# The shared expert's float32 products as three float32r products of split operands, with the next block's router ahead of the down products

**Profiler page.** How to read it: one execution, slowest core, us unless ns; L and a number is a source line. 1 busy time by engine, 2 the same in 40 slices (tenths; PEclk the granted TensorE clock), 3 DMA queues, 4 the chain that set the end, 5 groups by cost and what they waited for, 6 DMA issues and landing times.

```text
span 4165.4 us, 79245 instructions
## 1 busy us (share of the span) xinstructions
PE 3571.0 (86%) x22400; PEld 1846.2 (44%) x22400; DVE 2544.2 (61%) x5861; ACT 1999.9 (48%) x4384; POOL 1604.4 (39%) x1991
## 2 busy tenths in 40 slices
PE   8999999945546999899898898989889898898997
PEld 5555555533322444444444344444444444344443
DVE  3444444432215777677777777777677777677775
ACT  2333333311102656565565655656565565555665
POOL 1111111146645444444454444444443443444431
PEclk9999999967767999999999999999999999999999
DMA  3222222246642232232223222232222222222221
GB/s 111 91 91 91 91 88 88 81 144 147 150 89 66 51 84 65 61 73 57 77 55 80 69 62 74 54 80 65 63 70 56 80 52 79 69 61 73 55 72 45
DMA packets 273933, 323.59 MB, mean 78 GB/s; under 512 B 81520, under 2 KB 198000, under 8 KB 273280
## 3 DMA queue, kind: packets, MB, share of 16 engines
q1 hardware_dynamic: 214112, 219.98, 19.0%
q0 software_dynamic: 54816, 81.91, 8.8%
q10 hardware_dynamic: 4608, 16.78, 1.0%
HBM read 115.44 MB, written 83.92 MB: 48 GB/s over the span
## 4 chain that ended last, share of the span: by engine, by line
PE 48%; DVE 9%; issue 7%; ACT 5%; SPq 1%; ACTq 0%; DVEq 0%; POOL 0%; DMA 0%; POOLq 0%
PE ps_o L1310 14%; PE ps_m L1278 11%; PE ps_s L1297 10%; PE ps_x L1252 5%; DVE mx L1143 5%; ACT probs L1088 3%; PE ps_m L1281 2%; PE ps_s L1300 2%; PE ps_x L1324 2%; PE ps_x L1266 2%; DVE s_d L1184 1%; DVE mx L1148 1%; ACT gate L1062 1%; DVE s_d L1188 1%; ACT L1062 0%
## 5 line engine op out<-in xcount | busy, mean ns | idle before, releaser
L1143 DVE TENSOR_REDUCE mx<-ps_m 128x1 f32<-128x512 f32 (+3 forms) x3072 | 1551.3, 551 | 680.2 <-PE ps_m L1281 464.7
L1088 ACT ACTIVATE probs<-ps_s 128x512 f32<-128x512 f32 (+3 forms) x3072 | 1302.2, 494 | 642.5 <-PE ps_s L1300 467.6
L1297 PE MATMUL ps_s<-qs,ks 99*128 99x512 bf16 (+3 forms) x3072 | 892.4, 337 | 159.8 <-ACT probs L1088 113.9
L1278 PE MATMUL ps_m<-ks,qs 96*128 96x512 bf16 (+3 forms) x3072 | 933.5, 335 | 34.3 <-DVE mx L1143 25.3
L1310 PE MATMUL ps_o<-probs,v 128*32 128x512 f32 (+3 forms) x6144 | 666.4, 506 | 0.1
L1297 PEld LDWEIGHTS ps_s<-qs,ks 99*128 99x128 bf16 x3072 | 287.7, 99 | 653.2 <-ACT probs L1088 381.0
L1278 PEld LDWEIGHTS ps_m<-ks,qs 96*128 96x128 bf16 x3072 | 297.2, 99 | 543.7 <-DVE mx L1143 378.2
L388 PE MATMUL ps_gu<-xnT,w_gu 128*128 128x512 f32 x1024 | 453.9, 599 | 10.9 <-DVE act L314 10.9
L1281 PE MATMUL ps_m<-mask_qk,ident_bf 128*128 128x128 bf16 x2048 | 449.9, 224 | 0.0
L1300 PE MATMUL ps_s<-mask_kq,ident_bf 128*128 128x128 bf16 x2048 | 425.0, 222 | 0.0
L990 POOL DMA_DIRECT2D oT<-o_norm x512 | 244.3, 485 | 271.8 <-DVE o_norm L1176 252.2
(11 more groups left out here) (111 smaller groups left out, 3921.6 us busy)
## 6 DMA issues: line engine op xcount, KB each, us to landing
qs<-part SPq DMA_DIRECT2D x1280, 32.0 KB, 2.0
ks<-part SPq DMA_DIRECT2D x1280, 32.0 KB, 2.0
x_t<-in_L_attn_x_dram SPq DMA_DIRECT2D x32, 512.0 KB, 4.2
table_dram<-xn SPq DMA_DIRECT2D x32, 512.0 KB, 3.0
xnT_dram<-xnT ACTq DMA_DIRECT2D x32, 512.0 KB, 2.8
y_dram<-y_t POOLq DMA_DIRECT2D x32, 512.0 KB, 3.4
e_w_gu<-fn_expert_gate_up_w_dram SPq DMA_DIRECT2D x64, 256.0 KB, 2.9
xT<-xnT_dram SPq DMA_DIRECT2D x32, 512.0 KB, 3.9
```

Of the source, the lines that this page charges most:

```text
L1088: act.activation(probs[:, u % 2, h, 0:w], ps_s[:, (u * GH + h) % NBUF, 0:w], ACT.Exp, scale=HD ** -0.5).then_inc(p_done, 1)
L1143: dve.tensor_reduce(mx[:, kh, h, qt:qt + 1], ps_m[:, c % NBUF, 0:w], AX_X, ALU.max).then_inc(mx_done, 1)
L1278: last = pe.matmul(ps_m[:, c % NBUF, 0:w], qs[g][0:NT, h, qt * P:(qt + 1) * P], ks[g][0:NT, h, kh * HALF:kh * HALF + w], start=True, stop= ...
L1297: last = pe.matmul(ps_s[:, (u * GH + h) % NBUF, 0:w], ks[g][0:NT + NPART, h, kt * P:(kt + 1) * P], qs[g][0:NT + NPART, h, q0:q0 + w], star ...
```

**Old kernel.**

| what | value |
| --- | --- |
| time, median of 3 runs | 4167.28 us (4159.74 to 4172.27) |
| span of the profiled execution | 4165.4 us |
| busy share: PE, DVE, ACT, POOL | 86%, 61%, 48%, 39% |
| gate/up matmuls (L388), PE busy | 453.9 us, 1024 instructions |
| down matmuls (L410), PE busy | 229.1 us, 1024 instructions |
| granted TensorE clock, 100 to 800 us | 1.00 |

**Computes.**

```python
xn = _layernorm(x, axis=-1)                       # 16384 tokens x 256
gu = xn @ shared_gate_up_w                        # 256 x 1024
shared = _silu(gu[:, :Is]) * gu[:, Is:] @ shared_down_w   # Is = 512, down 512 x 256
shared = shared * jax.nn.sigmoid(xn @ shared_gate_w)
logits = xn @ gate_w                              # 64 experts, top 8
...
out = x + attention(xn) * _silu(y + shared)
```

**Modification.** The gate/up weights, the down weights, xnT and act each get a pair of float32r tiles: "hi", a ScalarE copy into float32r, and "lo", GpSimd's difference of the float32 tile and hi. Each float32 product of the shared expert becomes three float32r products (hi hi, lo hi, hi lo) into the same PSUM accumulation. The weights are split once at the start; xnT is split per block in two halves, act in four. The router stays in float32, and that of the next block is placed ahead of this block's down products.

```diff
+        PRODUCTS = ((0, 0), (1, 0), (0, 1))
...
+                def rest_of_weights():
+                    pool.wait_ge(weights_hi, 2)
+                    pool.tensor_tensor(gu_parts[1][:, :, :], w_gu[:, :, :], gu_parts[0][:, :, :], ALU.subtract).then_inc(weights_lo, 1)
...
+                def rest_of_xnT(n, u, i, early):
+
+                    if not early:
+                        pool.wait_ge(gu_done, (n - 1) * NJ)
+                    for c in range(DC):
+                        pool.wait_ge(xnT_hi, n * DC + (c + 1))
+                        pool.sem_inc(waited, 1)
+                        pool.tensor_tensor(xnT_parts[1][:, u, c, :], xnT[:, u, c, :], xnT_parts[0][:, u, c, :],
+                                           ALU.subtract).then_inc(xnT_lo, 1)
+
+                def rest_of_act(n, j, early):
+
+                    if not early and j == 0:
+                        pool.wait_ge(down_done, n * BT)
+                    pool.wait_ge(act_hi, n * NJ + (j + 1))
+                    pool.sem_inc(waited, 1)
+                    pool.tensor_tensor(act_parts[1][:, j, :], act[:, j, :], act_parts[0][:, j, :], ALU.subtract).then_inc(act_lo, 1)
+
                 def finish(n, u, i, early, last):
+                    rest_of_act(n, 0, early and u == 0)
                     if not last:
                         invert(*following(n, u, i))
+                    for j in range(1, NJ):
+                        rest_of_act(n, j, False)
+                    if not last:
+                        rest_of_xnT(*following(n, u, i))
...
                     for c in range(DC):
                         act_e.wait_ge(transposed, n * DC + (c + 1))
                         act_e.activation(xnT[:, u, c, :], ps_td[:, c, :], ACT.Copy).then_inc(xnT_done, 1)
-                    act_e.wait_ge(xnT_done, (n + 1) * DC)
+                    for c in range(DC):
+                        act_e.wait_ge(xnT_done, n * DC + (c + 1))
+                        act_e.activation(xnT_parts[0][:, u, c, :], xnT[:, u, c, :], ACT.Copy).then_inc(xnT_hi, 1)
                     act_e.dma_start(xnT_dram[n], xnT[:, u]).then_inc(xnT_out[u], 16)
...
+                    def hi_of_act(j):
+
+                        if not (early and u == 0) and j == 0:
+                            act_e.wait_ge(down_done, n * BT)
+                        act_e.wait_ge(act_done, n * NJ + (j + 1))
+                        act_e.activation(act_parts[0][:, j, :], act[:, j, :], ACT.Copy).then_inc(act_hi, 1)
+
                     for j in range(NJ):
...
                         act_e.activation(silu[:, j % 2, :], ps_gu[:, j % 2, 0, :], ACT.Silu).then_inc(silu_done, 1)
+                        if j > 0:
+                            hi_of_act(j - 1)
+                    hi_of_act(NJ - 1)
                     if not last:
                         turned(*following(n, u, i))
...
-                        if not (early and u == 0) and j == 0:
-                            dve.wait_ge(down_done, n * BT)
+                        if not (early and u == 0):
+                            dve.wait_ge(act_lo, (n - 1) * NJ + (j + 1))
                         dve.wait_ge(silu_done, n * NJ + (j + 1))
...
+                def work(n, u, i, early, last_block):
+
+                    pe.wait_ge(xnT_lo, (n + 1) * DC)
                     for j in range(NJ):
...
                         for k in range(2):
+                            f = k * IS + j * P
                             for c in range(DC):
-                                f = k * IS + j * P
-                                last = pe.matmul(ps_gu[:, j % 2, k, :], w_gu[:, c, f:f + P], xnT[:, u, c, :],
-                                                 start=(c == 0), stop=(c == DC - 1))
+                                for a, b in PRODUCTS:
+                                    last = pe.matmul(ps_gu[:, j % 2, k, :], gu_parts[a][:, c, f:f + P], xnT_parts[b][:, u, c, :],
+                                                     start=(c == 0 and (a, b) == PRODUCTS[0]),
+                                                     stop=(c == DC - 1 and (a, b) == PRODUCTS[-1]))
                         last.then_inc(gu_done, 1)
...
                     if not last_block:
-                        pe.wait_ge(xnT_done, (n + 2) * DC)
-                    pe.wait_ge(act_done, (n + 1) * NJ)
+                        route(*following(n, u, i))
+                    pe.wait_ge(act_lo, (n + 1) * NJ)
                     for t in range(BT):
                         for j in range(NJ):
-                            last = pe.matmul(ps_td[:, t // 2, (t % 2) * D:(t % 2 + 1) * D], act[:, j, t * P:(t + 1) * P],
-                                             w_down[:, j, :], start=(j == 0), stop=(j == NJ - 1))
+                            for a, b in PRODUCTS:
+                                last = pe.matmul(ps_td[:, t // 2, (t % 2) * D:(t % 2 + 1) * D],
+                                                 act_parts[b][:, j, t * P:(t + 1) * P], down_parts[a][:, j, :],
+                                                 start=(j == 0 and (a, b) == PRODUCTS[0]),
+                                                 stop=(j == NJ - 1 and (a, b) == PRODUCTS[-1]))
                         last.then_inc(down_done, 1)
                 turn(0, 0, 0, True)
+                route(0, 0, 0, True)
```

More of the change, by code:

```diff
@@ L7 @@
 F32 = mybir.dt.float32
+F32R = mybir.dt.float32r
 BF16 = mybir.dt.bfloat16
@@ L47, in feed_forward @@
         w_down = sb("w_down", [P, IS // P, D])
+        gu_parts = [sb(f"w_gu_{part}", [P, DC, 2 * IS], F32R) for part in ("hi", "lo")]
+        down_parts = [sb(f"w_down_{part}", [P, IS // P, D], F32R) for part in ("hi", "lo")]
         ident = sb("ident", [P, P])
@@ L60, in feed_forward @@
         xnT = sb("xnT", [P, 2, DC, BLK])
+        xnT_parts = [sb(f"xnT_{part}", [P, 2, DC, BLK], F32R) for part in ("hi", "lo")]
         logits = sb("logits", [P, 2, BT, E + 1])
@@ L78, in feed_forward @@
         act = sb("act", [P, IS // P, BLK])
+        act_parts = [sb(f"act_{part}", [P, IS // P, BLK], F32R) for part in ("hi", "lo")]
         y_t = sb("y_t", [P, 2, BT, D])
@@ L123, in feed_forward @@
         act_done = sem("act_done")
+        weights_hi = sem("weights_hi")
+        weights_lo = sem("weights_lo")
+        xnT_hi = sem("xnT_hi")
+        xnT_lo = sem("xnT_lo")
+        act_hi = sem("act_hi")
+        act_lo = sem("act_lo")
         down_done = sem("down_done")
@@ L187, in invert @@
                     pool.tensor_tensor(rstd[:, u], var_eps[:, u], neg_half[:, :], ALU.pow).then_inc(rstd_done, 1)
+                def rest_of_weights():
+                    pool.wait_ge(weights_hi, 2)
+                    pool.tensor_tensor(gu_parts[1][:, :, :], w_gu[:, :, :], gu_parts[0][:, :, :], ALU.subtract).then_inc(weights_lo, 1)
+                    pool.tensor_tensor(down_parts[1][:, :, :], w_down[:, :, :], down_parts[0][:, :, :],
+                                       ALU.subtract).then_inc(weights_lo, 1)
+                def rest_of_xnT(n, u, i, early):
[12 more added lines that the diff above has]
+                    pool.tensor_tensor(act_parts[1][:, j, :], act[:, j, :], act_parts[0][:, j, :], ALU.subtract).then_inc(act_lo, 1)
                 def finish(n, u, i, early, last):
+                    rest_of_act(n, 0, early and u == 0)
                     if not last:
                         invert(*following(n, u, i))
+                    for j in range(1, NJ):
+                        rest_of_act(n, j, False)
+                    if not last:
+                        rest_of_xnT(*following(n, u, i))
                     pool.wait_ge(wts_done, n + 1)
@@ L202, in _ @@
                 invert(0, 0, 0, True)
+                rest_of_weights()
+                rest_of_xnT(0, 0, 0, True)
                 per_block(pool, finish)
@@ L220, in turned @@
                         act_e.wait_ge(router_done, n - 1)
+                        act_e.wait_ge(xnT_lo, (n - 1) * DC)
                     for c in range(DC):
@@ L251, in work @@
                                          scale=gate_sig[:, u, t:t + 1]).then_inc(y_done, 1)
+                act_e.wait_ge(weights_in, 16 * 4)
+                act_e.activation(gu_parts[0][:, :, :], w_gu[:, :, :], ACT.Copy).then_inc(weights_hi, 1)
+                act_e.activation(down_parts[0][:, :, :], w_down[:, :, :], ACT.Copy).then_inc(weights_hi, 1)
                 turned(0, 0, 0, True)
@@ L369, in turn, with route @@
                         last.then_inc(transposed, 1)
-                def work(n, u, i, early, last_block):
+                def route(n, u, i, early):
                     if not (early and u == 0):
```

**Forecast.** TensorE was taken to set the feed-forward pace: a period of 24.2 us, 1.6 less, times 31 saves 50 us, against about 8 us paid once for splitting. It predicted 4,118 us, range 4,065 to 4,175.

**Effect.** Change in run time: +0.77%.

The changed kernel takes 4190.98 us (median of 4; 4189.56 to 4198.5) against 4163.51 us for the kernel before in the same comparison: a ratio of 1.0077, 95% interval 1.0056 to 1.0097. It is slower by 0.8%, where faster was forecast. The profiled execution spans 4196.8 us.

What follows compares the result with a forecast made beforehand.

Steps and rivals of the forecast that it cites:

- a float32r product to make one pass: Feed-forward products on TensorE: three float32r passes, about 0.22 us each at 512 columns, replace a float32 product's four.
- Down takes 5.5 us: Down products in each feed-forward block: three passes instead of four cut TensorE's time from 7.14 to about 5.5 us.
- the forecast 11.7: Gate/up per block: 13.95 us falls to about 10.3, held up 1.4 by VectorE's and ScalarE's chain; 11.7 in the sum.
- The gap from the end of gate/up to the router: TensorE between gate/up and down: waiting grows from 3 to about 5.1 us through act splits and the xnT copy.
- the router as before, 1.9 us: Next block's router, placed in front of down behind the xnT copy: still costs 1.9 us of the period.
- The forecast block: Feed-forward period, down start to down start: 5.5 + 11.7 + 5.1 + 1.9 = 24.2 us, against about 25.8 before.
- 50 us gained: Feed-forward stage: 1.6 us less per period, times 31, is 50 us.
- 8 us paid once: Splitting the weights and the first xnT: costs about 8 us once.
- The strongest way to lose: Float32r products at 0.436 us per 512 columns: 10 us more a block, about 4,480 us; slower overall given 0.20.

**Why the prediction was wrong.**

The main cause of the slowdown is TensorE's clock. The change makes TensorE wait 3.1 us in every block of the feed-forward stage, between the counts per expert and the next block's router; before, the longest wait of a block was about 1.5 us (41.4 us in 27 waits). Behind the longer wait the granted clock is at its lower level, 1.2 GHz, for about 6.8 us of each block, and the clock of the stage averages 0.88 instead of 1.00. With 44 needless products put into that wait, and order, splits and waits left as they were, the clock read 1.00 and the kernel took 4109.58 us instead of 4190.98: the lost clock costs 81 us, more than the 52 us by which the changed kernel without that loss is faster than the kernel before (4161.87 in the same comparison).

The Trainium skill (TensorE: Matmul & The Clock Gate, "HAM oscillation — how this bites in real kernels") describes this mechanism: when TensorE waits too long between bursts of products, each burst begins at half clock, and the loss is paid in every round of the loop. The trace agrees: the router's 16 instructions behind the wait take 3.68 us, against 1.90 us before.

Point by point:

- The forecast took a float32r product to make one pass. This held: products start 0.23 us apart at 512 columns and 0.12 us at 256, at full clock. Down takes 5.5 us in the kernel with the filled wait, as forecast; gate/up takes 12.2 us (326.0 to 338.2 us in the changed kernel) instead of the forecast 11.7.
- The gap from the end of gate/up to the router was to grow from 3 to 5.1 us. It held too: 4.9 us (338.2 to 343.1). But the forecast called the whole gap waiting; the transposes and the counts stand in it, and TensorE's idle time grew from about 1.5 us to 3.1 us.
- Behind that gap the forecast paid the router as before, 1.9 us, and down 5.5 us. This is the step that failed. The forecast charged TensorE's idle time once, as time, and kept the full-clock prices for what stands behind it. The router took 3.7 us and down 6.7 us (319.3 to 326.0). The forecast block was 24.2 us; with the clock held it measured 24.5 us, without it 27.3 us.
- The forecast of 4118 us is near the 4109.58 us of the kernel with the wait filled, in part by luck. It set its block against one of 25.8 us, but the blocks of the kernel before are alternately 25.7 and 26.9 us long, 26.3 on average; and its own terms, 50 us gained and 8 us paid once, lead from 4167 to 4125 us.
- The strongest way to lose was put down to a float32r product that costs two passes (4480 us). It measured one; a clock that falls was not among the ways to lose.
- The new order was given no gain of its own, and the products were to bring all of it. It is nearly the other way round. The new order alone, with float32 products, took 4100.01 us, 61 us less than before, because the router fills the wait for the last act tile and TensorE has next to none left. The split products alone, in the old order, took 4192.6 us, 31 us more than before; with their wait filled, 4150.19 us, only 12 us less. Put on top of the new order, the splits cost 91 us (4100.01 to 4190.98): they place a ScalarE copy of act ahead of the xnT copies that the router needs.
- What sits in the 3.1 us wait of the changed kernel: VectorE's last act ends at 314.2 us, ScalarE's hi copy of it takes 0.63 us, the xnT copies 1.07 us, and only then can the router start, at 315.9. The transposes that these copies read had been done at 312. With the copies moved ahead of that hi copy the kernel took 4092.41 us, 99 us less. Against the new order with float32 products (4100.01 us) that is no difference clear of noise: the runs of the two overlap (4082.7 to 4104.2 us, and 4091.98 to 4106.94). The clock still falls in every second block (0.96 on average), and these blocks take 24.6 us instead of 23.1. Without that loss some 15 blocks would be 1.5 us shorter, an estimate of 20 us or so from these rows; it was not tried.

**What to carry to other kernels.**

Shortening an engine's work by a quarter is worth little where it then waits for the copies that make the shorter work possible; count what the new operands' producers put ahead of other copies in their own queues. When a sum holds an idle stretch of TensorE that is longer than any in the trace at hand, price what comes behind it at half clock as well, and look for independent work to place in the wait, here the next block's router. Undo the halves of a combined change one at a time: here the new order alone was worth 61 us, and the split products on top of it cost 91.

**What was not expected of the hardware.**

The time is not monotonic in TensorE's work: 44 extra products a block, 2.6 us of work for TensorE, made the changed kernel 81 us faster, because its wait of 3.1 us was followed by 6.8 us at half clock, while waits of 1.5 us in the kernel before left the clock at 1.00. The length of a wait does not tell by itself what follows. With the xnT copies moved ahead, each block had a 0.5 us wait, the router, and a 1.1 us wait, and the clock fell in every second one, behind 0.56 and 1.04 us and not behind 0.47 and 1.12. With the split products in the old order, a wait of 3.6 us was followed by only 3.4 us at half clock. Why is open.

GpSimd's subtractions slow some of VectorE's instructions. Two groups of VectorE in the feed-forward stage (busy us, mean ns | idle), of the kernel before:

```profile
L285 DVE TENSOR_SCALAR xn<-x_t,meanvar,rstd 128x256 f32<-128x256 f32 x128 | 50.9, 460 | 11.7 <-POOL rstd L187 11.7
L269 DVE BATCH_NORM_STATS2 stats<-x_t 128x6 f32<-128x256 f32 x128 | 44.9, 413 | 0.2
```

and of the changed kernel:

```profile
L344 DVE TENSOR_SCALAR xn<-x_t,meanvar,rstd 128x256 f32<-128x256 f32 x128 | 74.9, 646 | 10.3 <-POOL rstd L199 10.3
L328 DVE BATCH_NORM_STATS2 stats<-x_t 128x6 f32<-128x256 f32 x128 | 44.9, 413 | 0.2
```

The normalisations (xn) went from 460 to 646 ns on average, and the statistics stayed at 413. A subtraction runs beside both, as one block of the changed kernel shows (start us, us):

```profile
305.37 1.41 DVE L328 BATCH_NORM_STATS2 stats<-x_t 128x6 f32<-128x256 f32 x4
...
305.92 1.28 POOL L223 TENSOR_TENSOR act_lo<-act,act_hi 128x512 fp32r<-128x512 f32 x1 [4.55 <-ACT act_hi L286]
...
308.56 2.37 DVE L344 TENSOR_SCALAR xn<-x_t,meanvar,rstd 128x256 f32<-128x256 f32 x4 [0.22 <-POOL rstd L199]
308.85 1.29 POOL L223 TENSOR_TENSOR act_lo<-act,act_hi 128x512 fp32r<-128x512 f32 x1 [0.42 <-ACT act_hi L286]
```

Of the four normalisations at 308.56 the second starts with the subtraction, at 308.89, and takes 1.40 us, to just behind its end; the other three take 0.40 to 0.42 us each. The four statistics take 1.41 us, as in the kernel before (1.40), with a subtraction beside them. The Trainium skill (SBUF — State Buffer, "Terms") says that VectorE and GpSimd share a pair of SBUF ports which one holds for a whole instruction while the other is blocked; the trace agrees for the normalisation, and for the statistics it shows no blocking. What this costs the kernel was not measured.
